# A graph convolution with routed experts: new joints between stages, one-hot products in batches, and a new order on TensorE

### Which function is being tuned?

```
x = x + gelu(batch_norm(gcn_conv(layernorm(x))))        # 6250 x 512, 106250 edges
x = x + ffn(layernorm(x))

gcn_conv:  xw = x @ W.T
           out = segment_sum(dinv[row] * dinv[col] * xw[row], col) + b
ffn:       probs = softmax(x @ gate_w.T)                # 16 experts
           top_v, top_i = top_k(probs, 4);  top_v = softmax(top_v)
           routed = sum over e of combine[:, e] * mlp_e(x)      # 512 -> 256 -> 512
           shared = (mlp_16(x) + mlp_17(x)) / 2
           out = routed + shared
```

### What was edited?

On the neighbour sum, TensorE turns the sum of the tile before ahead of adding the self rows of the tile, loads the table values of the next tile ahead of the projection, and finishes the last-but-one tile ahead of the last tile's sum. The rows of x for the next stage are loaded once the sum has ended, and no longer once BatchNorm's coefficients are known. The biases of the second layer come out of 16 small products (the two shared biases' mean is added to each expert's, as a row's four weights add up to 1), in place of a broadcast load of 16 rows and of bias products in the shared experts. The one-hot matrices are made 16 columns at a time; ScalarE scales one of them. The first experts' weights are loaded when the gate's logits are done, and the shared experts' first rows after the first superblock. Some tiles move to other places of SBUF to make this possible.

```diff
+CB = 4 * TOP
+BATCHES = -(-T * TOP // CB)
...
@@ sync @@
-            sp.wait_ge(s_hmv, 1)
-            sp.dma_start(b2_two, b2[EXPERTS:NE].unsqueeze(0)).then_inc(s_b2s, 16)
-            for t in range(8):
+            sp.wait_ge(s_agg, T + 1)
+            for t in range(2):
+                move_rows(t, t)
+            sp.wait_ge(s_wlo, NE)
+            sp.dma_start(b2_in[0:SHARED, :], b2[EXPERTS:NE]).then_inc(s_b2, 16)
+            sp.dma_start(b2_in[SHARED:NE, :], b2[0:EXPERTS]).then_inc(s_b2, 16)
+            for t in range(2, 8):
                 move_rows(t, t % 4)
-            for q in range(3):
-                sp.wait_ge(s_b2p, 1)
-                sp.dma_start(b2_rows[q:q + 1, :], b2_part[:, q, :]).then_inc(s_b2r, 16)
...
-            sp.wait_ge(s_tok, 1)
+            sp.wait_ge(s_lgc, T)
             for j in range(2):
                 sp.dma_start(wsb[:, j, :], wtab[j]).then_inc(s_wl[j], 16)
-            sp.dma_start(b2r[:, :, :], b2[0:EXPERTS].unsqueeze(0).to_broadcast([P, EXPERTS, D])).then_inc(s_b2, 16)
...
+            sp.wait_ge(s_l2, 1)
             for w in range(2):
                 load_xs(w, w, 2)
                 load_x1(w, w)
@@ gpsimd @@
+            pool.wait_ge(s_wlo, NE)
+            link(pool.tensor_copy(b2_w[0:NE], ident[0:NE, SHARED:NE].unsqueeze(2).to_broadcast([NE, EXPERTS, P])))
+            pool.memset(b2_w[0:SHARED], 1.0 / SHARED).then_inc(s_bw, 1)
...
-            pool.wait_ge(s_b2s, 16)
-            link(pool.memset(ones_rows, 1.0))
-            link(pool.tensor_tensor(b2_sum, b2_two[:, 0, :], b2_two[:, 1, :], ALU.add))
-            link(pool.tensor_scalar(b2_sum, b2_sum, scale_w2[0:1], scale_h[0:1], ALU.mult, ALU.mult))
-            for q in range(3):
-                link(pool.tensor_copy(b2_part[:, q, :], b2_sum))
-                if q < 2:
-                    link(pool.tensor_tensor(b2_sum, b2_sum, b2_part[:, q, :], ALU.subtract))
-            pool.sem_inc(s_b2p, 1)
...
+            pool.iota(iota_r, [[1, P], [0, CB]], base=0, channel_multiplier=0, allow_small_or_imprecise_dtypes=True).then_inc(s_bc, 1)
@@ vector @@
-            def places(t, g, wait):
-                for k in range(TOP):
-                    if wait:
-                        dve.wait_ge(s_inv, t * TOP + k + 1 - TOP)
-                    nc.vector.tensor_scalar(oh_r[:, k, :], iota16[:, :], r_f[:, bass.ds(t, 1), k:k + 1].rearrange("p a k -> p (a k)"), None, ALU.is_equal)
-                    nc.vector.tensor_scalar(oh_b[:, k, :], iota_b, b_f[:, bass.ds(t, 1), k:k + 1].rearrange("p a k -> p (a k)"),
-                                            vcol[:, bass.ds(t - g * TG, 1)], ALU.is_equal, ALU.mult).then_inc(s_ohr, 1)
+            def places(i):
+                b, at, n = i % 2, i * CB, min(CB, T * TOP - i * CB)
+                if i >= 2:
+                    dve.wait_ge(s_inv, i - 1)
+                nc.vector.tensor_tensor(oh_r[:, b, :, 0:n], iota_r[:, :, 0:n], r_h[:, at:at + n].unsqueeze(1).to_broadcast([P, P, n]), ALU.is_equal).then_inc(s_ohr, 1)
+                nc.vector.tensor_tensor(oh_b[:, b, 0:n, :], iota_b.unsqueeze(1).to_broadcast([P, n, RB]),
+                                        b_h[:, at:at + n].unsqueeze(2).to_broadcast([P, n, RB]), ALU.is_equal).then_inc(s_ohb, 1)
@@ scalar, after the first Exp of the routing @@
+            for e in range(EXPERTS):
+                act.wait_ge(s_b2m, e + 1)
+                nc.scalar.activation(b2r[:, e, :], bank[6 + e % 2][:, :], ACT.Copy).then_inc(s_b2c, 1)
...
+            for i in range(BATCHES):
+                act.wait_ge(s_ohr, i + 1)
+                if i >= 2:
+                    act.wait_ge(s_inv, i - 1)
+                for t in range(i * CB // TOP, min(T, (i + 1) * CB // TOP)):
+                    c = t * TOP % CB
+                    last = nc.scalar.activation(oh_v[:, i % 2, :, c:c + TOP], oh_r[:, i % 2, :, c:c + TOP], ACT.Copy, scale=vcol[:, t % TG:t % TG + 1])
+                last.then_inc(s_ohv, 1)
@@ tensor @@
+            def self_rows(t, par):
                 pe.wait_ge(s_yself, 16 * t + 16)
                 nc.tensor.matmul(agg_b[par][:, :], ident16[:, :], yself[:, 0:D], start=False, stop=False)
                 nc.tensor.matmul(agg_b[par][:, :], ident16[:, :], yself[:, D:2 * D], start=False, stop=True).then_inc(s_agg, 1)
...
             def pair(h):
+                limits = bounds(2 * h + 1)
                 for j in range(2):
-                    gather_sum(2 * h + j + 1, (j + 1) % 2)
+                    gather_sum(2 * h + j + 1, (j + 1) % 2, limits)
                     turn(2 * h + j)
+                    self_rows(2 * h + j + 1, (j + 1) % 2)
+                    if j == 0:
+                        limits = bounds(2 * h + 2)
                     project(2 * h + j)
...
-            with pe.Fori((MAX_FROM + NE) // 2, T // 2) as h:
+            with pe.Fori((MAX_FROM + NE) // 2, T // 2 - 1) as h:
                 pair(h)
+            gather_sum(T - 2, 1, bounds(T - 2))
+            self_rows(T - 2, 1)
+            for t in (T - 3, T - 2):
+                turn(t)
+                project(t)
+            gather_sum(T - 1, 0, bounds(T - 1))
+            self_rows(T - 1, 0)
             turn(T - 1)
             project(T - 1)
...
+            pe.wait_ge(s_bw, 1)
+            pe.wait_ge(s_b2, 32)
+            for e in range(EXPERTS):
+                if e >= 2:
+                    pe.wait_ge(s_b2c, e - 1)
+                nc.tensor.matmul(bank[6 + e % 2][:, :], b2_w[0:NE, e, :], b2_in[0:NE, :], start=True, stop=True).then_inc(s_b2m, 1)
...
-            for g in range(GROUPS):
+            for i in range(BATCHES):
+                g = i * CB // (TOP * TG)
                 o = bank[4 + g // 2][:, g % 2 * RB:(g % 2 + 1) * RB]
-                with pe.Fori(g * TG, min(T, (g + 1) * TG)) as t:
-                    for k in range(TOP):
-                        pe.wait_ge(s_ohr, t * TOP + k + 1)
-                        nc.tensor.matmul(o, oh_r[:, k, :], oh_b[:, k, :], start=False, stop=False).then_inc(s_inv, 1)
+                pe.wait_ge(s_ohb, i + 1)
+                pe.wait_ge(s_ohv, i + 1)
+                for c in range(min(CB, T * TOP - i * CB)):
+                    mm = nc.tensor.matmul(o, oh_v[:, i % 2, :, c], oh_b[:, i % 2, c, :], start=False, stop=False)
+                mm.then_inc(s_inv, 1)
...
-                        if u == 0:
-                            nc.tensor.matmul(bank[4 + q][:, :], ones_rows, b2_rows, start=True, stop=False)
```

More of the change, by code:

```diff
@@ L7 @@
 F16 = mybir.dt.float16
-BF16 = mybir.dt.bfloat16
 I32 = mybir.dt.int32
@@ L190, in views @@
             return out_views
-        logits, wk, slot_i, tok_i = views(wraw[:, :, :, :].rearrange("p a b n -> p (a b n)").bitcast(F16), [
-            ((T, EXPERTS), F32), ((T, TOP), F32), ((T, TOP), I32), ((RB + 4,), I32)])
+        logits, wk, slot_i, tok_i, b2_in, b2_w = views(wraw[:, :, :, :].rearrange("p a b n -> p (a b n)").bitcast(F16), [
+            ((T, EXPERTS), F32), ((T, TOP), F32), ((T, TOP), I32), ((RB + 4,), I32),
+            ((D,), F32), ((EXPERTS, P), F32)])
         xr, x1, xn, x_ts, g_tile = views(arena, [((2, D), F32), ((4, D), F32), ((2, D), F32)] + [((2, KD, P), F32)] * 2)
@@ L197, in gnn_ffn @@
         xn_row = views(arena[:, 12288:], [((2, 2 * D), F16)])[0]
[L198 to L202, removed]
         G = (T, EXPERTS)
-        (probs, hot, tmp_a, tmp_b, cum_a, cum_b, rank_s, mask16, rev16, top_v, vec_a, vec_b, r_f, b_f, tval,
-         oh_r, oh_b, iota_b, vcol, ebt, iota_sb) = views(big16, [
+        (probs, hot, tmp_a, tmp_b, cum_a, cum_b, rank_s, mask16, rev16, top_v, vec_a, vec_b, r_f, r_h, b_h,
+         oh_r, oh_v, oh_b, iota_r, iota_b, vcol, ebt, iota_sb) = views(big16, [
@@ L207, in gnn_ffn @@
             (G, F32), ((TOP,) + G, F32), (G, F32), (G, F32), (G, F32), (G, F32), (G, F32), (G, F16), (G, F32), ((TOP, T), F32),
[L208 to L218, removed]
+            ((TOP, T), F32), ((TOP, T), F32), ((T, TOP), F32), ((T * TOP,), F16), ((T * TOP,), F16),
@@ new lines, in gnn_ffn @@
+            ((2, P, CB), F16), ((2, P, CB), F16), ((2, CB, RB), F16), ((P, CB), F16), ((RB,), F16), ((TG,), F32), ((ROUTED_SB, EXPERTS), F32), ((ROUTED_SB,), F32)])
+        (tot_e, pre_e, pre_e2, blk_e) = views(w_sb[:, 2, :].bitcast(F16), [((EXPERTS,), F32), ((EXPERTS,), F32), ((EXPERTS,), F32), ((EXPERTS,), I32)])
+        tok_f = w_sb[:, 1, 0:RB + 4]
+        wsb = big16[:, 2 * T * D - 8 * WL:].rearrange("p (w n) -> p w n", w=2)
+        b2r = arena[:, :].bitcast(F32).rearrange("p (e d) -> p e d", d=D)
@@ L219, in gnn_ffn @@
+        yk = arena[:, :].bitcast(F32).rearrange("p (a k d) -> p a k d", a=4, k=TOP)
+        xg, x_in, x_hl, g_s, hh, hl, y_s, xs, x1r, acc, gs_s, hhs, hls = views(big16, [
+            ((2, 2, 2 * D), F16), ((2, 2 * D), F16), ((2, 2, KD, P), F16),
+            ((KH, SB), F32), ((KH, SB), F16), ((KH, SB), F16), ((2, 2, D), F32), ((2, 2, 2 * D), F16),
             ((2, D), F32), ((4, D), F32), ((UNITS, SB), F32), ((UNITS, SB), F16), ((UNITS, SB), F16)])
```

(76 more changed lines are left out.)

### What did one profiled run look like?

One profiled execution on the slowest core, in us unless ns is written; L12 is line 12 of the kernel. 1 busy time (PEld: TensorE's weight loads), 2 busy tenths in 40 slices (PEclk: granted clock), 3 DMA queues, 4 the chain that ended last, 5 costly groups with the idle time before them and its releaser, 6 DMA issues.

```text
span 2676.5 us, 56323 instructions
## 1 busy us (share of the span) xinstructions
PE 2082.0 (78%) x13423; PEld 1343.1 (50%) x13424; DVE 1578.5 (59%) x3986; ACT 880.5 (33%) x1816; POOL 1359.4 (51%) x1539
## 2 busy tenths in 40 slices
PE   7427777776766766667599265999999999989998
PEld 7403333333333333333489212767667766766665
DVE  8863444443334445443488896666566566657777
ACT  7640111111111101111499200455445445534333
POOL 1237777776777777777233001333333333367676
PEclk9999998898998888889655555999999999999999
DMA  6177888877777888887266403565656556578887
GB/s 228 55 260 236 272 270 272 263 248 217 236 213 246 291 286 296 292 283 254 76 235 229 167 0 149 173 201 183 196 189 199 194 185 199 185 241 288 279 285 253
DMA packets 232862, 590.38 MB, mean 221 GB/s; under 512 B 30721, under 2 KB 50049, under 8 KB 228098
## 3 DMA queue, kind: packets, MB, share of 16 engines
q0 software_dynamic: 99840, 327.24, 39.6%
q1 hardware_dynamic: 66770, 138.83, 14.6%
q10 hardware_dynamic: 66224, 124.01, 13.0%
HBM read 454.68 MB, written 135.27 MB: 220 GB/s over the span
## 4 chain that ended last, share of the span: by engine, by line
PE 44%; issue 15%; DMA 13%; DVE 11%; POOL 8%; DVEq 5%; ACT 3%; ACTq 1%; SPq 0%; POOLq 0%
PE bank L1493 12%; PE bank L1511 10%; DMA arena<-ytab,idx 9%; POOL arena L541 6%; PE bank L1361 6%; PE bank L1480 4%; PE bank L1553 3%; PE bank L1436 3%; DMA big<-xntab 2%; DVE arena L1085 2%; PE bank L1420 2%; DVE sel L771 2%; PE bank L1428 1%; PE bank L1388 1%; ACT wraw L1125 1%
## 5 line engine op out<-in xcount | busy, mean ns | idle before, releaser
L541 POOL DMA_INDIRECT arena<-ytab,idx x832 | 811.2, 975 | 350.6 <-issue 202.3
L1361 PE MATMUL bank<-arena,sel 128*128 x1664 | 498.2, 437 | 219.5 <-SPq L398 195.9
L1493 PE MATMUL bank<-big 128*128 128x256 f16 (+1 forms) x3792 | 438.4, 274 | 13.6 <-issue 12.3
L1361 PEld LDWEIGHTS bank<-arena,sel 128*128 x1664 | 175.9, 106 | 531.6 <-issue 463.5
L1493 PEld LDWEIGHTS bank<-big 128*128 128x128 f16 x3792 | 370.2, 99 | 90.9 <-issue 19.6
L769 DVE COPY idx<-src_i x416 | 83.5, 201 | 516.4 <-PE bank L1361 444.6
L1511 PE MATMUL bank<-big 128*128 128x512 f16 x1296 | 297.4, 379 | 0.0
L594 POOL DMA_INDIRECT big<-xntab,idx x220 | 211.0, 959 | 124.8 <-POOL idx L590 88.2
L590 POOL COPY idx<-wraw 128x2 int32 (+1 forms) x110 | 20.1, 182 | 487.0 <-DVE big L1010 332.3
L1163 ACT ACTIVATE agg_ts<-bank 128x512 f32<-128x512 f32 x49 | 29.3, 597 | 696.6 <-PE bank L1381 696.6
L623 POOL DMA_INDIRECT big<-btab,idx x196 | 209.5, 1069 | 94.4 <-issue 40.1
(11 more groups left out here) (266 smaller groups left out, 2824.0 us busy)
## 6 DMA issues: line engine op xcount, KB each, us to landing
btab<-big ACTq DMA_DIRECT2D x108, 512.0 KB, 4.6
wraw<-in_w ACTq DMA_DIRECT2D x68, 512.0 KB, 7.2
wtab<-wspl ACTq DMA_DIRECT2D x18, 1024.0 KB, 5.9
big<-wtab SPq DMA_DIRECT2D x18, 1024.0 KB, 4.9
arena<-ytab,idx POOLq DMA_INDIRECT x832, 3.7
big<-in_x SPq DMA_DIRECT2D x7, 1792.0 KB, 18.7
ytab<-arena SPq DMA_DIRECT2D x49, 256.0 KB, 2.1
yself<-ytab ACTq DMA_DIRECT2D x49, 256.0 KB, 7.8
```

The costliest lines, as they stand in the source:

```text
L541: pool.indirect_dma_start(rows[:, k, :], None, ytab, bass.IndirectOffsetOnAxis(ap=idx[:, k:k + 1], axis=0)).then_inc(s_gather[q], 16)
L1361: mm = nc.tensor.matmul(agg_b[par][:, :], weights(q), rows_flat[:, bass.ds(slot * (PACK * 2 * D) + (2 * q + part) * D, D)], start=(opens a ...
L1493: mm = nc.tensor.matmul(o, w1_parts[:, u, k, m * P:(m + 1) * P], x_hl[:, 0:nq, v, k, :], start=(k == 0 and u == 0 and v == 0), stop=(k == ...
```

### How fast was the old version?

| | |
|---|---|
| median of three runs | 2680.46 us |
| profiled execution, its time | 2678.25 us |
| its span | 2676.5 us |
| TensorE matmuls, busy | 2082.0 us (78%) |
| VectorE, busy | 1578.5 us (59%) |
| ScalarE, busy | 880.5 us (33%) |
| GpSimd, busy | 1359.4 us (51%) |
| mean DMA rate | 221 GB/s |

### Did it help?

Run time went down by 1.7%.

The changed kernel takes 2636.09 us (median of four runs, 2629.95 to 2637.10) against 2680.24 us for the kernel before (four runs): a ratio of 0.9833, 95% interval 0.9816 to 0.9851, or 44 us less. The profiled execution took 2636.81 us, with a span of 2635.1 us.

A forecast was written before the change was run, and what follows sets the result against it. The prediction took four stages standing one after another, GpSimd's gathers pacing the neighbour sum. Savings of 15, 5, 5, 32, 11 and 7 us add to 75 us, giving 2605 us, range 2570 to 2640.

The forecast's parts named there:

- the neighbour sum: Stage paced by GpSimd's gathers: 15 us credited for less waiting, 5 us for one projection leaving the path after the last gather.
- the shared experts: Last stage: removing 49 bias products of about 0.22 us saves 10.6 us, of which 7 us was credited.
- the attend stage: BatchNorm and gate: earlier rows of x and no shared-bias chain on GpSimd save 5 us, a guess.
- the first gather of the routed experts: Routed experts' start: without weights and bias broadcast in its queues, landing takes 4 us, not 15.14; 11 us saved.
- the one-hot stage: Routing: 196 dependent rounds taking 82.3 us become thirteen batches, the stage takes 50 us; 32 us saved.
- 0.95 for "faster": Whole kernel: chance given to a faster time; same had 0.02 and slower 0.03.
- a new order on TensorE: Neighbour sum: turning sums before self rows hides up to 30.2 us of waiting for ScalarE, earlier table loads a little; 15 us credited.
- TensorE delays VectorE's selection by freeing ring slots late at a tile's end: Neighbour sum: the step by which TensorE's late freeing makes GpSimd wait for the selection; behind the 15 us credit.
- The 143 us: Neighbour sum: GpSimd's 143.0 us of waiting for VectorE's selection, the most that can be won, part before the first gather.
- Finishing the last-but-one tile ahead of the last tile's sum: Neighbour sum's end: one projection of 3.85 us with its turn and copies leaves the path after the last gather; 5 us.
- VectorE's batch: Routing: VectorE builds 2048 plus up to 3648 elements in about 3.2 us a batch, thirteen batches.
- its way to the other side: Slower case, chance 0.03: broadcast operands halve VectorE's speed, routing saves nothing, later self rows cost 25 us; 2686 us.

### Why was the prediction nearly right in time and wrong in its parts?

The time of 2636.09 us fell inside the range of 2570 to 2640, near its upper end; the forecast was 2605 and a saving of 75 us, and the saving was 44. The main cause of the measured saving is work taken off three waits in the middle of the kernel: 20.8 us from building the one-hot matrices in batches, 14.9 us from taking the shared-bias chain out of the attend stage, and 11.7 us at the first gather of the routed experts, which no longer shares the queues with bulk loads. These make 47.4 us of a 41.4 us difference between the two profiled spans; the other stages took back 6 us.

That the time fell inside the range was in part luck. The neighbour sum, the one-hot stage and the shared experts came out some 41 us short of their credits, and the attend stage, put at 5 us by a guess, gave 9.9 us more; without that surplus the time would have been about 2646 us, outside the range. And 0.95 for "faster" was too sure if a change counts from 2% on: the saving is 1.7%.

**The neighbour sum was forecast to give 20 us; it gave none that can be told from its scatter (+1.3 us in the two profiles).** The forecast credited 15 us of it to a new order on TensorE. The step that failed was that TensorE delays VectorE's selection by freeing ring slots late at a tile's end. With the old order put back the kernel took 2630.9 us, no more than with the new one. With half of the gathered products left out it took 2629.1 us, and GpSimd waited for the selection as long as before the change (143.1 us between 140 and 1190 us, against 143.0). The gathers set the pace. The kernel before, from 175 to 1240 us, gathers by line and GpSimd's wait in them (us in total, times, longest):

```profile
L541 POOL DMA_INDIRECT arena<-ytab,idx x805 | 785.4, 976 | 280.2 <-issue 195.9 <-DVE sel L771 84.3
POOL arena L541 <- DVE sel L771: 84.3, 163, 4.7
```

The gap between two gathers that wait for nothing is 0.30 us, about 242 us in all, so the 805 gathers at 976 ns with their gaps fill 1027 of the 1065 us. The 143 us that the forecast took as the most to be won, part of it before the first gather, hold 62.5 us of one such wait, up to 171.1 us, which stands in all the kernels; and of the 84.3 us behind it about 49 are that smallest gap, 163 times. Some 35 us could be won, and TensorE's order was not the cause of even that; what is the cause stays open. What TensorE saved became waiting for landed rows: 177.8 us before, 201.8 after.

**Finishing the last-but-one tile ahead of the last tile's sum was forecast to give the other 5 us of that stage.** Its tail did get shorter: 7.4 us from taking the last rows to the last copy (1281.5 to 1288.9) in place of 13.5 (1274.2 to 1287.7). But finishing two tiles ahead of the last sum kept TensorE from the last tile's ring slots until 1271.4 us, and the last rows came 7.3 us later. A shorter tail was bought with a later start.

**The attend stage was put at 5 us, by a guess, and gave 14.9.** The forecast named the mechanism, no shared-bias work on GpSimd and earlier rows of x, and missed the size. With only the shared-bias chain moved behind that stage, the kernel before took 2665.85 us, 14.5 us less by its ratio (9 to 20 by the interval), and the stage took 186.5 us, against 200.9 before and 186.0 in the changed kernel: the whole of the gain. GpSimd's eight small operations and SyncE's three small stores stood in the same streams as the stage's scales and row stores, and the chain shows those waiting behind them. The earlier load of x brought under 1 us.

**The one-hot stage was put at 32 us and gave 20.8.** The mis-sized term was VectorE's batch: 3.2 us forecast, 5.0 measured, because the operand repeated along the innermost dimension made 3648 elements take 3.87 us and not 2.06. The forecast had broadcast operands that halve VectorE's speed as its way to the other side; that came for one of the two operations of a batch, and the stage still saved 20.8 us. With both operands moving along the innermost dimension the same thirteen operations, 44688 elements per partition in all, took 25.2 us in place of 48.5, so the layout, not the size, was the price. The Trainium skill's "VectorE: DVE Perf Modes" (Mode 2×_1P) says that two packed results a cycle need 16-bit types and a step of one; this trace agrees, with 1.77 elements per ns against 0.92. Yet that layout made the whole kernel slower, 2654.7 us, since TensorE's products then took 0.42 us each. Ahead of the stage, the longer iota that the batches need, 2.43 us on GpSimd, stands on the chain before VectorE's first step: a cost that the forecast put at nothing.

**The first gather of the routed experts was put at 11 us and gave 11.7.** It landed in 3.50 us in place of 15.14. DMA issues in the kernel before, 1640 to 1665 us (KB each, median us from issue to landing; four row loads of 256 and 512 KB are not shown):

```profile
big<-in_b SPq DMA_DIRECT2D x1, 4096.0 KB, 17.9
big<-wtab SPq DMA_DIRECT2D x2, 1024.0 KB, 6.2
...
big<-xntab,idx POOLq DMA_INDIRECT x4, 14.3
```

and in the changed kernel, 1605 to 1622 us, where only gathers ran:

```profile
big<-xntab,idx POOLq DMA_INDIRECT x5, 3.4
```

The kernel before with only the bias chain moved still has these loads there, and its first gather took 15.13 us. That the loads are the cause is read from the traces; no run put one of them back, so which weighed most stays open.

**The shared experts were put at 7 us and gave none (+2.0 us).** The forecast credited 7 of about 11 us that their 49 bias products take on TensorE (its 10.6 is low: at the 2.69 us for twelve that it quotes they are 11.0). The step that failed was to take the products' time for time on the path. With 49 products of the same size put back the kernel took 2631.07 us and the stage 326.0 us, against 329.0 without them. The chain ran through TensorE, VectorE's sums, the stores and the next rows' load; with that load taken out of it by an earlier issue the stage still took 326.3 us, and GpSimd's gathers of results stood on the chain. This reads as two loops of nearly equal length, where shortening one link of either shows nothing. What a lighter gather would bring wasn't tried.

### What carries over to other kernels?

Before you credit idle time of a gathering or issuing engine, take off its wait before the first instruction and the gap that stands between any two of them; only the rest can be won, and a run that halves the suspected engine's work tells whether it is the cause. Small one-off work belongs behind a paced stage, not inside the streams that feed it: eight short operations on one engine and three small stores cost 14.5 us here. Batching dependent rounds paid here even with each batch far from its best price, but choose the layout by both its writer and its reader: where VectorE gained 23.3 us by it, TensorE's products took 46.8 us longer (81.9 against 35.1).

### What did the runs show of the hardware?

A product of 228 float16 columns took 0.42 us when its moving columns lay 16 elements (32 bytes) apart, and 0.20 us in the early batches of the changed kernel, where they lay side by side; the granted clock was 0.50 (the 1.2 GHz level) in both stretches. The Trainium skill's "SBUF — State Buffer" (Door 1: The DMA port swizzle) says that each access that crosses to a new 16-byte line pays a penalty; this pair agrees in direction, and no run here tried a spacing in between.

With half the products left out of the neighbour sum, TensorE had less to do and was granted less: a mean clock of 0.72 over 175 to 1240 us against 0.86 in the changed kernel. The time did not suffer, as the gathers set the pace.
